# Graph network on 50,000 nodes: the join merged into the last node step, half-size one-hots in the sort, the back scan inside the gather

## The chip, the cores and the metric

The kernel runs on one core of a Trainium2 chip. The metric is the time of one execution on the device, in microseconds (us). Five engines work on their own instruction streams and meet at semaphores: TensorE (PE in the profile, its weight loads PEld), VectorE (DVE), ScalarE (ACT), GpSimd (POOL) and SyncE (SP). SyncE issues the plain DMAs here, GpSimd the indirect ones.

## The reference

A graph network in two parts, on tables of 50,000 rows of 48 numbers, with 50,000 edges (src, dst).

```python
h = _ln(h + agg / tot[:, None], gn, bn)
for i in range(L):                                  # L = 4
    Q = _ln(h @ Wq[i], gq[i], bq[i]); K = _ln(h @ Wk[i], gk[i], bk[i])
    score = (Q[src] * K[dst]).sum(-1) + 0.1 * (edge_attr * Q[src][:, :40]).sum(-1) + logm[dst]
    alpha = ...                                     # softmax of score over the edges of one src
    aggi = segment_sum(alpha[:, None] * (h[dst] @ Wm[i]), src)
    z = concatenate([h, aggi], -1) @ Wu[i]
    z = where(z > 0, z, 0.01 * z)
    h = _ln(h + z, go[i], bo[i])
x = _layernorm(x + h)                               # the join
x = _layernorm(x + two_graph_convolutions(x, src, dst))
```

## The kernel before

The program is a chain of blocks. Each has one instruction stream per engine, and a barrier of all engines ends it, so no work of one block overlaps the next. Edges are first sorted by src (`sort_edges`); from then on all tables stand in the order of the sorted edges, with a node's row at one of them. A table has 392 rows on each of 128 partitions, and blocks walk it in 28 chunks of CH = 14.

Sort (`sort_edges`). For each chunk ScalarE turns a row of low digits (`lo_row`, broadcast to all partitions by a DMA at L685) into transposed one-hots: `turn(n, part)` squares the difference (L721) and takes 1 minus it, cut at zero (L725), 1792 elements at a time, in 4 parts. Between these it copies the running table of counts out of PSUM, `snapshot(b)` (L734), which TensorE needs before it may add the next two rows of edges (L832) and look up two rows (L840). VectorE turns the look-ups into `slot_i` (L802), and GpSimd scatters the payload by it (L851). SyncE's queue holds, in this order for each chunk, the load of `lo_row`, of the keys, a wait for the scatters of a chunk, and the payload load two chunks ahead.

Per layer there are seven blocks: weights; `qk_step` (Q into the SBUF table G, K into the table k_h_rows beside h); `segment_scan` backwards, which spreads Q from a node's last edge to all its edges; `edge_step`, where GpSimd gathers K and h by dst (L1671) into two buffers and VectorE makes the scores (L1696 to L1704), with ScalarE copying the h part into G (L1684); the softmax; a forward `segment_scan`; and `node_step("layer")`. In layers 0 and 1 VectorE and TensorE also rank half a sort of the pairs inside `edge_step` (`pairs_rank`), and GpSimd scatters those pairs in later blocks (L973).

A back scan (`scan_columns`) is 48 scans of 392 elements (L992), a turn of the carries through TensorE, and 48 multiply-adds (L1017) that add the carries.

`node_step("layer")` per chunk: `head` (L1350) writes the aggregate beside h, TensorE transposes (L1496), ScalarE copies (L1455), TensorE multiplies (L1509), ScalarE makes the leaky part (L1460), `begin` (L1372, L1373, L1387, L1388) adds and centres, ScalarE squares (L1479), `variance` (L1394), ScalarE's root (L1482), `finish` (L1404, L1411 to L1413) writes bufC, which SyncE stores. `node_step("join")` runs after the last layer: it loads x from slot_rows and h from k_h_rows, adds (L1385), norms (L1387 to L1409), and GpSimd scatters each row to its node's place (L1320). VectorE works on two halves of a chunk in turn (`Halves`), so that one half's result is awaited behind the other half.

## Time and profile before

| | us |
|---|---|
| median of the runs | 10425.05 |
| lowest and highest of three | 10417.58, 10437.82 |
| the profiled execution | 10406.97 |
| its span in the trace | 10405.3 |
| GpSimd busy | 5615.5 |
| VectorE busy | 5394.4 |
| TensorE's granted clock, share of full speed | 0.595 |

The profiled execution is one run, 18 us below the median; durations are taken from it. Since barriers separate the blocks, the span is read block by block, and the busy share of the whole says little of any one of them.

### The profile page before, as it was taken

Reading aid. Unit: us, or ns where it says so; the run is one execution under the profiler, and the core shown is the slowest. Engines: PE = TensorE matmul, PEld = TensorE weight load, DVE = VectorE, ACT = ScalarE, POOL = GpSimd, SP = SyncE. Lnnn points to the kernel's source line nnn. Section 1 sums busy time; section 2 is a strip of 40 time slices with the busy share of each in tenths; the row PEclk is TensorE's granted clock in tenths of the full one; section 3 lists DMA queues with packets and bytes.
Section 4 is the critical chain, followed back from the end, with each engine's and each line's share of the span. In section 5 each row is a group of like instructions: output and inputs, shape, how many; then the busy total and the mean of one; then the engine's idle time right before and its main releaser. Section 6 shows DMA issues by size and latency. Waiting matters only on the chain. (4 is left out here: it accounts for less than half of the span.)

```text
span 10405.3 us, 83397 instructions
## 1 busy us (share of the span) xinstructions
PE 3644.6 (35%) x18993; PEld 2866.0 (28%) x18993; DVE 5394.4 (52%) x14229; ACT 1601.6 (15%) x2816; POOL 5615.5 (54%) x5506
## 2 busy tenths in 40 slices
PE   7661774812343463434620066000700001420044
PEld 3551552502211452114620065000700001420044
DVE  8665554376777667786663486536822003100333
ACT  1440111312100231002310034000300000100011
POOL 1651777710276764767637500473077673767376
PEclk9785775555666566665655557555555555555555
DMA  1331224224221242212422124121331112221233
GB/s 49 106 107 51 78 80 67 51 36 81 58 52 37 39 74 58 51 36 41 76 53 51 36 54 92 36 52 25 72 64 44 17 20 62 60 40 20 59 67 71
DMA packets 1742964, 577.79 MB, mean 56 GB/s; under 512 B 1635222, under 2 KB 1675686, under 8 KB 1742246
## 3 DMA queue, kind: packets, MB, share of 16 engines
q1 hardware_dynamic: 1567014, 407.49, 18.2%
q0 software_dynamic: 175744, 168.14, 8.6%
q14 instruction: 148, 1.21, 0.0%
q8 instruction: 58, 0.95, 0.0%
HBM read 396.28 MB, written 178.90 MB: 55 GB/s over the span
## 5 line engine op out<-in xcount | busy, mean ns | idle before, releaser
L1671 POOL DMA_INDIRECT bufA<-k_h_rows,far_idx x1568 | 1617.2, 1031 | 2075.9 <-PEq L1651 815.8
L1310 POOL DMA_INDIRECT bufA<-scanned_rows,end_idx x784 | 757.0, 966 | 495.0 <-issue 248.7
L1496 PE MATMUL psw<-ident,hz 128*96 128x128 f32 x2352 | 527.8, 416 | 1167.2 <-DVEq L1354 1166.8
L1022 PE MATMUL psm<-ident,col 128*49 128x128 f32 (+2 forms) x12 | 5.2, 432 | 2352.6 <-DVEq L1001 2352.6
L1509 PEld LDWEIGHTS psm<-wz,xT 96*128 96x128 f32 x4704 | 803.7, 269 | 60.8 <-issue 60.1
L1509 PE MATMUL psm<-wz,xT 96*128 96x48 f32 x4704 | 811.9, 350 | 21.9 <-ACT xT L1455 20.9
L997 DVE TENSOR_TENSOR_SCAN G<-same_prev,G 128x392 f32 x343 | 297.7, 947 | 1006.2 <-PEq L110 1006.2
L1496 PEld LDWEIGHTS psw<-ident,hz 128*96 128x96 f32 x2352 | 445.7, 198 | 1202.9 <-issue 1182.4
L1022 PEld LDWEIGHTS psm<-ident,col 128*49 128x49 f32 (+2 forms) x12 | 1.7, 139 | 2354.4 <-DVEq L1001 2354.4
L851 POOL DMA_INDIRECT edges_by_src<-G,slot_i x392 | 381.9, 974 | 451.1 <-DVE slot_i L802 332.2
L1699 DVE TENSOR_TENSOR bufA<-bufA,gb 128x672 f32<-128x672 f32 x112 | 96.7, 864 | 923.5 <-DMA bufA<-k_h_rows,far_idx 923.5
L1455 ACT COPY xT<-psw 96x512 f32<-96x512 f32 (+1 forms) x672 | 318.8, 534 | 1667.0 <-PE psw L1496 1647.9
L973 POOL DMA_INDIRECT edges_by_dst<-pair,pos_i x392 | 443.5, 1131 | 206.4 <-issue 126.8
L973 POOL DMA_INDIRECT half_sorted<-pair,pos_i x392 | 443.0, 1130 | 205.8 <-issue 126.1
L501 POOL DMA_INDIRECT slot_rows<-G,slot_i x392 | 406.8, 1038 | 147.7 <-issue 122.6
L938 PE MATMUL psm<-bufD,upto_b 128*128 128x256 bf16 x782 | 267.4, 342 | 588.6 <-DVE farf L952 568.3
L1673 POOL DMA_INDIRECT bufC<-x_rows,far_idx x392 | 369.9, 944 | 176.0 <-issue 124.5
L1320 POOL DMA_INDIRECT x_rows<-bufC,node_i x392 | 385.1, 982 | 145.1 <-issue 123.5
L1684 ACT COPY G<-bufA 128x672 f32 x112 | 84.3, 753 | 2436.9 <-DVEq L1705 2436.9
L1347 DVE TENSOR_TENSOR hz<-bufA,has 128x384 f32<-128x384 f32 x112 | 52.0, 505 | 780.1 <-DMA bufA<-scanned_rows,end_idx 780.1
L1673 POOL DMA_INDIRECT bufC<-y_rows,far_idx x392 | 369.8, 943 | 142.9 <-issue 124.2
L1108 PE MATMUL psm<-ident,col 128*1 128x128 f32 x16 | 4.1, 407 | 1194.5 <-DVEq L1075 1194.5
(362 smaller groups left out, 11713.3 us busy)
## 6 DMA issues: line engine op xcount, KB each, us to landing
k_h_rows<-bufC SPq DMA_DIRECT2D x252, 336.0 KB
hz<-k_h_rows SPq DMA_DIRECT2D x224, 336.0 KB
bufD<-edges_by_src SPq DMA_DIRECT2D x140, 280.0 KB
hz<-low_digits_by_tile SPq DMA_DIRECT2D x28, 896.0 KB
hz<-keys_by_tile SPq DMA_DIRECT2D x28, 896.0 KB, 8.0
bufA<-k_h_rows,far_idx POOLq DMA_INDIRECT x1568
scanned_rows<-G SPq DMA_DIRECT2D x2, 9604.0 KB
hz<-slot_rows SPq DMA_DIRECT2D x56, 336.0 KB
```

The lines of the kernel that those rows point to most:

```text
L501: pool.indirect_dma_start(d_slot[:, :], bass.IndirectOffsetOnAxis(ap=slot_i[:, at:at + 1], axis=0), slot_row[n % 2][:, t, :], None).then_i ...
L851: pool.indirect_dma_start(d_edges[:, :], bass.IndirectOffsetOnAxis(ap=slot_i[:, at:at + 1], axis=0), pay[:, b, t, :], None).then_inc(sc[b] ...
L938: pe.matmul(behind, upto_b[:], pair_oh[:, (n - 1) % 4], **more)
L973: pool.indirect_dma_start(table[:, :], bass.IndirectOffsetOnAxis(ap=pair_at[:, t:t + 1], axis=0), pair[:, t, :], None).then_inc(s["o_sc"], 16)
L997: v.tensor_tensor_scan(g, same[:], g, 0.0, ALU.mult, ALU.add).then_inc(s["s_scan"], 1)
L1310: pool.indirect_dma_start(bufA[:, b, t, 0:HC], None, d_seg[:, :], bass.IndirectOffsetOnAxis(ap=end_idx[:, at:at + 1], axis=0)).then_inc(g[ ...
L1320: pool.indirect_dma_start(table_out[:, :], bass.IndirectOffsetOnAxis(ap=node_i[:, at:at + 1], axis=0), bufC[:, b, t, :], None).then_inc(st ...
L1455: act.copy(xT[:, q * 512:q * 512 + k * P], psw[0:2 * H, q, 0:k * P]).then_inc(s["u_cp"], 1)
L1496: last = pe.transpose(psw[0:2 * H, q, (t % 4) * P:(t % 4 + 1) * P], hz[:, b, t, :], ident[:])
L1509: done = pe.matmul(psm[:, 2 * (b % 2) + t // 8, (t % 8) * 64:(t % 8) * 64 + H], xT[:, t * P:(t + 1) * P], wz[:], start=True, stop=True)
L1671: pool.indirect_dma_start(bufA[:, b, t, :], None, d_kh[:, :], far).then_inc(g[b], 16)
L1673: pool.indirect_dma_start(bufC[:, b, t, :], None, table[:, :], far).then_inc(g[b], 16)
```

## The change

There are three edits. First, in the sort each one-hot operation works on 896 elements instead of 1792, in 8 parts instead of 4: a part follows each of a chunk's seven snapshots, and the last is followed by two. Second, `segment_scan(H, back=True)` is gone as a block: its scans, carries and multiply-adds stand at the start of `edge_step`, where GpSimd begins its gathers at once, into six buffers instead of two (`landing`); VectorE's and ScalarE's loops there are written out. In layer 1 the digits of the pairs move along. Third, `node_step("join")` is gone. The last layer's node step is `node_step("final")`, written out over its 28 chunks: after `finish(n)` VectorE adds x and centres (`begin2`), ScalarE squares and takes the root (`second`), VectorE sums the squares (`variance2`) and scales into bufC (`finish2`) one step later, and GpSimd scatters from there. x is loaded into bufD beside h, and a chunk's buffers are freed for the next loads by `finish2`. The last layer's h is no longer stored.

```diff
                     def turn(n, part):
 
-                        g, buf = part % 2, lo_T[:, n % 2]
+                        g, half, buf = part // 2 % 2, slice(part % 2 * (CH // 2 * P), (part % 2 + 1) * (CH // 2 * P)), lo_T[:, n % 2]
                         if part == 0:
                             if n >= 2:
                                 act.wait_ge(s["r_look"], (n - 1) * CH)
                             act.wait_ge(s["r_lo"], (n + 1) * 16)
-                        if part < 2:
-                            link(act.activation(buf[:, g], lo_row, ACT.Square, bias=minus[:, g:g + 1]))
-                            if part == 1:
+                        if part < 4:
+                            link(act.activation(buf[:, g, half], lo_row[:, half], ACT.Square, bias=minus[:, g:g + 1]))
+                            if part == 3:
                                 act.sem_inc(s["r_square"], 1)
                         else:
-                            link(act.activation(buf[:, g], buf[:, g], ACT.Relu, bias=1.0, scale=-1.0))
-                            if part == 3:
+                            link(act.activation(buf[:, g, half], buf[:, g, half], ACT.Relu, bias=1.0, scale=-1.0))
+                            if part == 7:
                                 act.sem_inc(s["r_turned"], 1)
 
...
-                    for part in range(4):
+                    for part in range(8):
                         turn(0, part)
                     for n in range(NCH):
                         for k in range(CH // 2):
                             snapshot(n * (CH // 2) + k)
-                            if n + 1 < NCH and k < 4:
+                            if n + 1 < NCH:
                                 turn(n + 1, k)
+                                if k == CH // 2 - 1:
+                                    turn(n + 1, 7)
...
+            final = mode == "final"
+            leaky = mode in ("layer", "final")
+            product = mode in ("layer", "final", "conv", "last")
             fetched = mode in ("conv", "last")
             n_ld = 16 * (1 + (table_add is not None))
-            n_st = 16 * (CH if mode == "join" else 1)
+            n_st = 16 * (CH if final else 1)
...
@@ -1402,6 +1403,11 @@
                         if norm:
                             v.wait_ge(s["u_root"], n + 1)
                             both(lambda q: v.reciprocal(root[:, rows[q]], root[:, rows[q]]))
+                        if final:
+                            both(lambda q: v.tensor_tensor(y[q], y[q], bc(root[:, rows[q]], H), ALU.mult))
+                            both(lambda q: v.tensor_tensor(y[q], y[q], bcm(gb[:, gain, :], size[q]), ALU.mult))
+                            both(lambda q: v.tensor_tensor(y[q], y[q], bcm(gb[:, gain + 1, :], size[q]), ALU.add))
+                            return
...
+                    total2, var2 = rank[:, 0], rank[:, 1]
+
+                    def begin2(n):
+
+                        y2 = [tmps[:, n % 2, r, H:2 * H] for r in rows]
+                        both(lambda q: v.tensor_tensor(y2[q], y_of(n)[q], bufD[:, n % RING, rows[q]], ALU.add))
+                        both(lambda q: v.tensor_reduce(total2[:, rows[q]], y2[q], AX.X, ALU.add))
+                        both(lambda q: v.scalar_tensor_tensor(y2[q], bc(total2[:, rows[q]], H), -1.0 / H, y2[q], ALU.mult, ALU.add))
+                        both.join()
+                        v.sem_inc(s["u_centred2"], 1)
+
+                    def variance2(n):
+                        v.wait_ge(s["u_sq2"], n + 1)
+                        both(lambda q: v.tensor_reduce(var2[:, rows[q]], bufA[:, 0, rows[q], 0:H], AX.X, ALU.add))
+                        both.join()
+                        v.sem_inc(s["u_var2"], 1)
+
+                    def finish2(n):
+
+                        y2 = [tmps[:, n % 2, r, H:2 * H] for r in rows]
+                        root2, to = digf[:, n % 2], bufC[:, n % 2]
+                        v.wait_ge(s["u_root2"], n + 1)
+                        both(lambda q: v.reciprocal(root2[:, rows[q]], root2[:, rows[q]]))
+                        v.wait_ge(st[n % 2], n // 2 * n_st + START)
+                        both(lambda q: v.tensor_tensor(to[:, rows[q]], y2[q], bc(root2[:, rows[q]], H), ALU.mult))
+                        both.join()
+                        v.sem_inc(s["u_done"], 1)
...
                     def step(it, last):
                         both.restart()
                         for b in range(RING):
-                            if fetched:
+                            if near:
                                 later(head, it, b + 2, last)
                             later(begin, it, b + 1, last)
-                            if not fetched:
+                            if not near:
                                 later(head, it, b + 3, last)
+                            n = it * RING + b
+                            if final and n:
+                                variance2(n - 1)
                             if norm:
                                 later(variance, it, b + 1, last)
+                            if final and n:
+                                finish2(n - 1)
                             finish(it, b)
-                    steps(v, step, ST)
+                            if final:
+                                begin2(n)
+                    if final:
+                        for it in range(ST):
+                            step(it, it == ST - 1)
+                        variance2(NCH - 1)
+                        finish2(NCH - 1)
+                    else:
+                        steps(v, step, ST)
...
-                            if mode == "layer" and not (last and b + 1 == RING):
+                            if leaky and not (last and b + 1 == RING):
                                 leak(n + 1, b + 1)
                             if product and not (last and b + 2 >= RING):
                                 copy(n + 2)
-                    steps(act, step, ST)
+                            if final and n:
+                                second(n - 1)
+
+                    def second(n):
+
+                        act.wait_ge(s["u_centred2"], n + 1)
+                        link(act.activation(bufA[:, 0, :, 0:H], tmps[:, n % 2, :, H:2 * H], ACT.Square))
+                        act.sem_inc(s["u_sq2"], 1)
+                        act.wait_ge(s["u_var2"], n + 1)
+                        link(act.activation(digf[:, n % 2], rank[:, 1], ACT.Sqrt, bias=eps[:], scale=1.0 / H))
+                        act.sem_inc(s["u_root2"], 1)
+                    if final:
+                        for it in range(ST):
+                            step(it, it == ST - 1)
+                        second(NCH - 1)
+                    else:
+                        steps(act, step, ST)
...
+        def edge_step(table=None, half=None, digits=None):
+
+
+            s = phase(nc, ["e_ld0", "e_ld1", "e_g0", "e_g1", "e_g2", "e_g3", "e_g4", "e_g5", "e_chain", "o_ld", *PAIR_SEMS, *SCAN], ["e_done", "e_cp"])
             scored = table is None
+            SLOTS = 6 if scored else 2
+            ld, g = [s["e_ld0"], s["e_ld1"]], [s[f"e_g{n}"] for n in range(SLOTS)]
+            landing = [bufA[:, 0], bufA[:, 1], hz[:, 0], hz[:, 1], hz[:, 2], hz[:, 3]]
             with nc.Block() as block:
...
-                        b = n % 2
-                        if n >= 2:
-                            pool.wait_ge(s["e_cp"], n - 1 + START)
+                        b = n % SLOTS
+                        if n >= SLOTS:
+                            pool.wait_ge(s["e_cp"], n - SLOTS + 1 + START)
                         for t in range(CH):
                             at = n * CH + t
                             far = bass.IndirectOffsetOnAxis(ap=far_idx[:, at:at + 1], axis=0)
                             if scored:
-                                pool.indirect_dma_start(bufA[:, b, t, :], None, d_kh[:, :], far).then_inc(g[b], 16)
+                                pool.indirect_dma_start(landing[b][:, t, :], None, d_kh[:, :], far).then_inc(g[b], 16)
...
                 def _(act):
-                    with act.Fori(0, IT) as it:
-                        for b in range(2):
-                            n = it * 2 + b
-                            act.wait_ge(g[b], (it + 1) * (16 * CH))
-                            if scored:
-                                act.wait_ge(s["e_done"], n + 1 + START)
-                            rows = bufA[:, b, :, H:2 * H] if scored else bufC[:, b]
-                            act.copy(G[:, bass.ds(n * CH, CH), 0:H], rows).then_inc(s["e_cp"], 1)
+                    for n in range(NCH):
+                        b = n % SLOTS
+                        act.wait_ge(g[b], (n // SLOTS + 1) * (16 * CH))
+                        if scored:
+                            act.wait_ge(s["e_done"], n + 1 + START)
+                        rows = landing[b][:, :, H:2 * H] if scored else bufC[:, b]
+                        act.copy(G[:, n * CH:(n + 1) * CH, 0:H], rows).then_inc(s["e_cp"], 1)
 
...
+                    scan_columns(v, s, H, True)
+                    v.wait_ge(s["s_fix"], H)
+                    if digits is not None:
+                        pairs_digits(v, s, digits)
+
+                    def scores(at, b, slot, landed, loaded):
+
+                        q_row, k_row, k_part = tmp[:, :, H:2 * H], landing[slot][:, :, 0:H], landing[slot][:, :, 0:RBF]
...
-                        v.wait_ge(g[b], landed)
...
+                if scored:
                     @block.tensor
                     def _(pe):
-                        pairs_products(pe, s, half)
+                        scan_carries(pe, s, H)
+                        if half is not None:
+                            pe.wait_ge(s["s_dve"], 3)
+                            pairs_products(pe, s, half)
...
-            segment_scan(H, back=True, digits=1 if layer == 1 else None)
-            edge_step(half=half)
+            edge_step(half=half, digits=1 if layer == 1 else None)
             softmax_weights()
             segment_scan(HC, part=None if half is None else (half, 0, SCAN_END))
-            node_step("layer", d_h, d_h, gain=4, part=None if half is None else (half, SCAN_END, NODE_END))
-        node_step("join", d_slot, d_x1, table_add=d_h)
+            if layer < LAYERS - 1:
+                node_step("layer", d_h, d_h, gain=4, part=None if half is None else (half, SCAN_END, NODE_END))
+            else:
+                node_step("final", d_h, d_x1, table_add=d_slot, gain=4)
```

ScalarE in the sort, one chunk, before (L721 and L725 one-hots, L734 snapshot):

```order
L721 ACTIVATE G<-hz,col 128x1792
L734 COPY G<-psw 128x392
L725 ACTIVATE G<-G 128x1792
L734 COPY G<-psw 128x392
L725 ACTIVATE G<-G 128x1792
L734 COPY G<-psw 128x392 x4
L721 ACTIVATE G<-hz,col 128x1792
L734 COPY G<-psw 128x392
L721 ACTIVATE G<-hz,col 128x1792
```

and after the change, where L721, L725 and L734 are the same operations:

```order
L721 ACTIVATE G<-hz,col 128x896
L734 COPY G<-psw 128x392
L721 ACTIVATE G<-hz,col 128x896
L734 COPY G<-psw 128x392
L721 ACTIVATE G<-hz,col 128x896
L734 COPY G<-psw 128x392
L721 ACTIVATE G<-hz,col 128x896
L734 COPY G<-psw 128x392
L725 ACTIVATE G<-G 128x896
L734 COPY G<-psw 128x392
L725 ACTIVATE G<-G 128x896
L734 COPY G<-psw 128x392
```

Each snapshot now has a half-size one-hot operation ahead of it, and the first squares are spread over four snapshots rather than two.

VectorE at the entry to the scores of layer 2, before, from the end of the back scan's last multiply-add (L1017) to the first chunk's scores (L1696 to L1704); L1031 ends the scan's block:

```order
L1017 SCALAR_TENSOR_TENSOR G<-trail,col,G 128x392
L1014 REGISTER_ALU
L1014 COMPARE_AND_BRANCH
L1031 UNCONDITIONAL_BRANCH
L1686 UNCONDITIONAL_BRANCH
L1707 UNCONDITIONAL_BRANCH
L61 ISA
L1696 ISA
L1696 TENSOR_TENSOR tmps<-G,gb 128x14x48
L1697 TENSOR_TENSOR tmps<-tmps,gb 128x14x48
L1698 ISA
L1699 TENSOR_TENSOR bufA<-bufA,gb 128x14x48
```

and after (L994 the 48 scans, which this list names SCALAR_TENSOR_TENSOR, L1001 to L1014 the carries; the 48 multiply-adds of L1019 and the scores, L1768 and on, follow in the same block):

```order
L1753 UNCONDITIONAL_BRANCH
L994 SCALAR_TENSOR_TENSOR G<-same_next,G 128x392 x48
L1001 COPY col<-G 128x48
L1002 COPY tmps<-trail 128x48
L1006 COPY row<-psm 48x128
L1007 COPY row<-psm 48x128
L1008 MEMSET row 48x128
L1010 SCALAR_TENSOR_TENSOR row<-row 48x127
L1014 COPY col<-psm 128x48
```

The scans now stand behind the start of the gather's block (L1753), and no block ends between them and the scores.

VectorE in the join before, one chunk (L1385 add, L1387 and L1388 centre, L1394 variance, L1404 and L1409 scale):

```order
L1385 TENSOR_TENSOR tmps<-hz,bufD 128x8x48
L1385 TENSOR_TENSOR tmps<-hz,bufD 128x6x48
L1387 TENSOR_REDUCE col<-tmps 128x8
L1387 TENSOR_REDUCE col<-tmps 128x6
L1388 SCALAR_TENSOR_TENSOR tmps<-col,tmps 128x8x48
L1388 SCALAR_TENSOR_TENSOR tmps<-col,tmps 128x6x48
L1394 TENSOR_REDUCE col<-tmp 128x8
L1394 TENSOR_REDUCE col<-tmp 128x6
L1404 RECIPROCAL col<-col 128x8
L1404 RECIPROCAL col<-col 128x6
L1409 TENSOR_TENSOR bufC<-tmps,col 128x384
L1409 TENSOR_TENSOR bufC<-tmps,col 128x288
```

and in the merged step after, from a chunk's second variance (L1436) through the next-but-one chunk's first (L1395) to the scaled output (L1447) and the start of the first norm's finish:

```order
L1436 TENSOR_REDUCE rank<-bufA 128x8
L1436 TENSOR_REDUCE rank<-bufA 128x6
L1395 TENSOR_REDUCE col<-tmp 128x8
L1395 TENSOR_REDUCE col<-tmp 128x6
L1445 RECIPROCAL digf<-digf 128x8
L1445 RECIPROCAL digf<-digf 128x6
L1447 TENSOR_TENSOR bufC<-tmps,digf 128x384
L1447 TENSOR_TENSOR bufC<-tmps,digf 128x288
L1405 RECIPROCAL col<-col 128x8
L1405 RECIPROCAL col<-col 128x6
L1407 TENSOR_TENSOR tmps<-tmps,col 128x8x48
L1407 TENSOR_TENSOR tmps<-tmps,col 128x6x48
```

The second norm of a chunk now stands a step behind its first norm, between `begin` and `finish` of later chunks; `begin2` (L1428 to L1430) ends the step.

## Rows read from the trace of the kernel before

**Rows 1.** Busy times of the page: engine, us, share of the span, instructions.
```profile
PE 3644.6 (35%) x18993; PEld 2866.0 (28%) x18993; DVE 5394.4 (52%) x14229; ACT 1601.6 (15%) x2816; POOL 5615.5 (54%) x5506
```

**Rows 2.** By stretch: length, busy PE, PEld, DVE, ACT, POOL, clock, DMA share, GB/s.
```profile
2696.80:2782.90 86.10, 0.96 (x3) 0.34 (x3) 83.59 (x103) 0.00 (x0) 0.00 (x0) 0.50 0.00 0
2782.90:3323.60 540.70, 231.73 (x1179) 100.68 (x1179) 401.79 (x1377) 21.07 (x28) 406.13 (x392) 0.68 0.26 51
3988.10:4075.50 87.40, 0.96 (x3) 0.33 (x3) 84.52 (x106) 0.00 (x0) 0.00 (x0) 0.50 0.02 5
5376.20:5914.00 537.80, 0.00 (x0) 0.00 (x0) 165.11 (x196) 21.08 (x28) 404.35 (x392) 0.50 0.26 51
7256.60:7539.00 282.40, 220.81 (x1176) 206.28 (x1176) 231.33 (x568) 108.06 (x226) 0.00 (x0) 0.58 0.37 68
7539.00:8076.70 537.70, 0.00 (x0) 0.00 (x0) 131.13 (x336) 30.12 (x57) 386.14 (x394) 0.50 0.25 54
3490.10:3794.20 304.10, 216.86 (x1176) 201.12 (x1176) 231.70 (x568) 108.16 (x226) 223.62 (x215) 0.59 0.37 64
```

**Rows 3.** GpSimd in order of time, under a back scan and a forward scan.
```profile
1650.32 1.50 POOL L1142 DMA_INDIRECT hz<-node_rows,far_idx  x1 [0.30 <-issue]
...
1683.47 24.73 POOL L1142 DMA_INDIRECT hz<-node_rows,far_idx  x1 [0.30 <-issue]
...
3406.47 38.92 POOL L973 DMA_INDIRECT half_sorted<-pair,pos_i  x1 [0.30 <-issue]
```

**Rows 4.** Waits in the gather of layer 0: total us, times, longest.
```profile
DVE bufA L1699 <- DMA bufA<-k_h_rows,far_idx: 117.3, 28, 7.9
...
POOL bufA L1671 <- issue: 124.4, 391, 2.1
```

**Rows 5.** Single lines: min, median, max ns; first and last start.
```profile
L1671 POOL DMA_INDIRECT bufA<-k_h_rows,far_idx x1568: 938/944/1622, 2784.0 to 7126.2; - x196
...
L1320 POOL DMA_INDIRECT x_rows<-bufC,node_i x392: 954/958/1356, 7562.8 to 8070.4; - x196
...
L851 POOL DMA_INDIRECT edges_by_src<-G,slot_i x392: 952/958/1227, 211.0 to 836.7; - x196
...
  DVE slot_i L802: 332.2, 21
```

**Rows 6.** Who waited for whom in the join.
```profile
DVE bufC L1409 <- DMA x_rows<-bufC,node_i: 268.6, 26, 16.3
...
DVE col L1394 <- DMA bufD<-k_h_rows: 68.0, 24, 3.2
```

**Rows 7.** VectorE, then TensorE, in order of time, node step of layer 3.
```profile
7270.30 0.92 DVE L1372 TENSOR_TENSOR tmp<-psm,tmp 128x384 f32<-128x384 f32 x2 [4.38 <-ACTq L1461]
7271.14 0.92 DVE L1373 TENSOR_TENSOR tmps<-tmp,hz 128x384 f32<-128x384 f32 x2
...
7277.57 0.92 DVE L1372 TENSOR_TENSOR tmp<-psm,tmp 128x384 f32<-128x384 f32 x2 [1.59 <-ACTq L1461]
...
7285.90 0.92 DVE L1413 TENSOR_TENSOR bufC<-tmps,gb 128x384 f32<-128x384 f32 x2
...
7263.02 3.17 PE L1496 MATMUL psw<-ident,hz 128*96 128x128 f32 x14 [48.91 <-DVEq L1354]
7266.01 3.24 PE L1509 MATMUL psm<-wz,xT 96*128 96x48 f32 x28
```

**Rows 8.** Order of time in the sort: start, us, instruction, wait before it.
```profile
500.07 0.17 DVE L802 CAST slot_i<-G 128x14 int32<-128x14 f32 x1
...
502.12 1.07 SPq L685 DMA_DIRECT2D hz<-low_digits_by_tile  x1
...
509.52 1.79 ACT L721 ACTIVATE G<-hz,col 128x1792 f32<-128x1792 f32 x1 [12.38 <-DMA hz<-low_digits_by_tile]
...
511.34 0.48 ACT L734 COPY G<-psw 128x392 f32<-128x392 f32 x1
```

More of the change, by code:

```diff
@@ L1279, in load @@
                             sp.dma_start(bufD[:, b], tiles(table_add)[:, at, 0:H]).then_inc(ld[b], 16)
-                    if mode != "join":
+                    if not final:
                         prime(sp, st)
@@ L1292, in step @@
                                 load(n + RING, b)
-                            if mode != "join":
+                            if not final:
                                 sp.dma_start(tiles(table_out)[:, bass.ds(n * CH, CH), :], bufC[:, b % 2]).then_inc(st[b % 2], 16)
@@ L1326, in _ @@
                     rows = [slice(0, 8), slice(8, CH)]
-                    if mode in ("first", "layer"):
+                    if mode in ("first", "layer", "final"):
                         total = G[:, :, H:HC].rearrange("p t a -> p (t a)")
@@ L1381, in begin @@
                                 both(lambda q: v.tensor_tensor(y[q], y[q], bufD[:, b, rows[q]], ALU.add))
-                        elif mode == "first":
+                        else:
                             both(lambda q: v.tensor_tensor(y[q], row[q], hz[:, b, rows[q], H:2 * H], ALU.add))
-                        else:
-                            both(lambda q: v.tensor_tensor(y[q], row[q], bufD[:, b, rows[q]], ALU.add))
                         if norm:
@@ L1464, in _ @@
                         copy(0)
-                    if mode == "layer":
+                    if leaky:
                         leak(0, 0)
```

48 lines of the change are left out of this document (21 added, 27 removed).

## The prediction

> **What bounds the kernel now.** I began with the busy times of the page: GpSimd is busy 5615 us and VectorE 5394 us of 10405 [rows 1]. Neither is near the span, and the chain that ended last covers only the last block, since every block ends in a barrier of all engines. So the kernel is a sum of some 47 blocks, and the question is what bounds each block that the change touches. I cut the span at the barriers and asked for busy times by stretch [rows 2]; the rows there come in the order: Q's back scan of layer 0, gather and scores of layer 0, the back scan of layer 1, gather and scores of layer 2, node step of layer 3, join, node step of layer 0.
>
> - Back scan: 86.1 us in layer 0 and 87.4 in layer 1; layers 2 and 3 repeat the first within 0.1. VectorE is busy 84 of them, GpSimd not at all.
> - Gather and scores: 540.7 us in layer 0 and 537.8 in layer 2, although VectorE works 402 us in the one and 165 in the other. GpSimd's 392 indirect DMAs take 406 and 404 us, so 1.034 us each. Between two of them lie 0.30 us [rows 3], 0.318 in the mean (124.4 us over 391, [rows 4]). 392 x (1.034 + 0.318) = 530: GpSimd bounds it in both layers, and VectorE waits 117.3 us for landings in layer 0 [rows 4]. The median is 0.944 us [rows 5]; the 0.09 above that, 36 us in a block, is what the score operations cost it.
> - Node step of layer 3: 282.4 us, GpSimd idle, VectorE busy 231. Join: 537.7 us with VectorE busy 131. There GpSimd's 392 scatters bound it: the first starts at 7562.8, the last at 8070.4, 1.298 us apart [rows 5], and VectorE waits 268.6 us for scatters to land and free bufC [rows 6].
> - Sort: the scatters run from 211.0 to 836.7 us, 22.3 us a chunk, where 14 x (0.958 + 0.30) = 17.6 would do, and GpSimd waits 332.2 us for slot_i [rows 5]. So something ahead of slot_i bounds it.
>
> **Part A, the join in the last node step.** It removes one block of 537.7 us and puts its 392 scatters under the node step's work. What is the pace of the merged block?
>
> GpSimd: a scatter is 0.958 us at the median [rows 5]. Beside the node step of layer 0 the 215 scatters took 223.6 us, 1.040 each [rows 2]: 17.7 us lost beside 231.7 us of VectorE work. The merged VectorE work is 231 + 131 = 362 us, so I take 17.7 x 362/231.7 = 27.7 us lost. 392 x 0.958 + 27.7 + 391 x 0.318 = 527 us, or 18.8 us a chunk. Bounds: 509 at the join's own cadence (392 x 1.298), and 543 if the loss doubles for half of the work (+16).
>
> VectorE: operations come in pairs of halves that overlap; the next pair starts 0.84 us after the last (7270.30 to 7271.14, [rows 7]). A merged step has 14 pairs (head 1, first norm 4 + 1 + 3, second norm 3 + 1 + 1) and two reciprocal pairs of 0.3: 12.4 us. Two waits for ScalarE come on top. variance2 is queued behind ScalarE's copies of the chunk after next, which wait for this step's head: 14 transposes 3.2 us [rows 7], a copy 0.5 and the second Square 0.75 (672 elements, by the line of part B), against four pairs, so about 1.5 us late. variance then waits for a square root and a Square, 1.3 us. With joins, some 16 us, below 18.8. TensorE needs 3.2 + 3.2 us a chunk [rows 7], and ScalarE's work is 108 + 30 us in all [rows 2]. So the scatter stays the bound, and VectorE's waits are hidden by 2.7 us a chunk. A load is issued when the chunk four ahead of it is finished, now in the middle of the following step; two pairs of loads landed 5.2 us after issue in the join (68.0 us waited over 24 heads, 2.8 us each [rows 6], that came 2.5 us of work after it), and 5.6 us of work lie between: hidden, barely.
>
> Start: the first chunk's begin is 13.7 us into the block and the second's 21.0, and the first chunk is finished at 30.2 [rows 7]. Its second norm comes a step later: begin2 2.6, head 1.0, begin 3.5, the waits and variances 4.7, finish2 1.2, so the first scatter stands at 43 us. End: 6.3 us from the last issue (8070.4) to the barrier at 8076.7, of which 1.3 is counted. Merged: 43 + 527 + 5 = 575, call it 576. Before: 282.4 + 537.7 = 820.1. **A: -244 us** (-262 at the join's cadence, -215 with the doubled loss and a start 13 us later).
>
> **Part B, half-size one-hots.** In the window shown slot_i of a chunk is cast at 500.07; the load of the row of low digits is issued at 502.12, after the scatters of an earlier chunk have landed and freed the payload load ahead of it in SP's queue; ScalarE waits for it until 509.52, then runs a Square of 1.79 us, and only at 511.34 the snapshot that TensorE waits for [rows 8]. So two chunks make a cycle: scatter, load, one-hots and blocks, slot_i, scatter. 626 us over 14 such pairs is 45 us. By the line through the Square (1.79 us, 1792 elements) and the snapshot (0.48 us, 392 elements) half of it, 896 elements, takes 0.96 us, so the first snapshot after the wait comes 0.82 us sooner; the later ones are mostly behind TensorE's products, with perhaps 0.2 us more. 13 cycles x 1.0 = **B: -13 us**. The four extra operations' fixed costs (4 x 0.11 us by that line) lie where ScalarE waits 12.38 us. Bounds: nothing, if TensorE hides it all, and -22 if every delay of a snapshot counts.
>
> **Part C, the back scan beside the gather.** It removes four blocks of 86 us and starts the gathers at once, six chunks deep. But GpSimd does not run freely beside the scan. The first-messages block shows exactly this mix, gathers under a back scan of 32 columns [rows 3]: beside the scans a DMA takes 1.43 us and the cadence is 1.73. Beside the second pass, the carries added by one multiply-add after another, one DMA lasts 24.73 us, the whole pass. The forward scan shows the same with 38.92 us for 49 columns [rows 3]. For 48 columns: 41.6 us of scans give 24 DMAs, 4 us of carries give 3, the last pass 2 or 3. Some 30 are done when the scan ends, which alone would take 30 x 1.25 = 37.5 us, so the scan costs the gather 86.2 - 37.5 = 48.7 us. The rest stays as it is: GpSimd goes on issuing, and the scores' cost of 36 us is only moved. VectorE needs 540.7 - 117.3 = 423 us without waits in layer 0, so 86 + 423 = 509, below 541 + 49 = 590: the gather remains the bound with the histogram work too. Gain per layer: scan block minus 48.7, so 37.4 + 38.7 + 37.5 + 37.5 = 151, **C: -151 us**. Bounds: 5.5 us more or less a layer (4 DMAs), so -129 to -173.
>
> The Trainium skill bears on this (SBUF — State Buffer, Who interferes with whom): VectorE and GpSimd share a port pair under an exclusive lock, and the loser blocks fully. The second pass agrees, with 24.73 and 38.92 us; the scans, with two SBUF inputs too, only stretch a DMA to 1.43. By full blocking in both passes C would be worth nothing. The same section says that a two-input tensor operation did not stall such DMAs; by that the gather would run on through all 86 us and C would be worth 344 us.
>
> **Sum.** -244 - 13 - 151 = -408 us. The profiled execution took 10407.0 us (span 10405.3) and so would take 9999; the median of the runs shown is 18 us above it, so 10425 - 408 = 10017, say 10018.
>
> **Rivals.**
> 1. VectorE bounds the merged block. If each step waits the full 5.2 us for its loads, it takes 16.1 + 5.2 = 21.3 us: 43 + 27 x 21.3 + 18 + 6 = 642, 66 more, total 10084. For it: only 0.4 us of slack before the head. Against: 2.7 us of slack in the pace. Chance 0.13.
> 2. The scan locks the gather out from beginning to end: C is 0, total 10168. For it the long DMA of the second pass; against it the sixteen DMAs at 1.43 us beside the scans. Chance 0.03.
> 3. The gather runs through the scan undisturbed: 344 instead of 151, total 9825. Both long DMAs speak against it. Chance 0.02.
> 4. Slower than before: the loads of the merged block. They are asked for late, and if a pair landed in 25 us rather than 5.2, since they share the queues with the scatters' packets, a step would last 16.1 + 25 - 5.6 = 35.5 us: 43 + 27 x 35.5 + 24 = 1026, total 10468. It decides from a step of 33.9 us, a landing of 23.4. The DMA engines are 25% busy in the join [rows 2], which speaks against it. Chance 0.02.
> 5. The gains are eaten elsewhere, within what can be told from no change. Chance 0.02.
>
> **How the numbers follow.** The forecast has 0.78. Its own range adds the bounds: 10425 - 457 = 9968 to 10425 - 344 = 10081; the first rival ends at 10084, so 9965 to 10095 holds what is wanted. A measurement of this kernel tells about 0.2%, 21 us, from no change. Faster holds the forecast and rivals 1 to 3: 0.96; within 0.2% 0.02; slower 0.02.
>
> **What would show it.** A: a merged block near 576 us, first scatter at about 43 us, GpSimd without gaps over 0.4 us afterwards, VectorE waiting in finish2 for scatters to land; wrong if GpSimd waits for finish2 each chunk. B: a sort block near 823 us instead of 835, with the load still waited for. C: four blocks of 585 to 590 us, DMAs of 1.43 us for 42 us and then one of about 38 us, and VectorE waiting for landings to the end; wrong if VectorE never waits, or if the long DMA spans the scans as well.

## The result and the profile after

The changed kernel took 10046.49 us (median of 4 runs, 10026.86 to 10048.28), the kernel before 10424.33 us beside it: ratio 0.9632, 95% interval 0.9615 to 0.9648, so 378 us less. The forecast of 10018 us was 28 us low, inside its range. The profiled execution is the fastest of the four, 10026.86 us; its span is 10024.9 us, 380.4 less than before.

The same cut at the barriers as before gives, block by block:

| block | before, us | after, us | difference | predicted |
|---|---|---|---|---|
| sort | 835.5 | 827.4 | -8.1 | B: -13 |
| back scan + gather, layer 0 | 626.8 | 584.1 | -42.7 | -37.4 |
| the same, layer 1 | 625.8 | 582.3 | -43.5 | -38.7 |
| the same, layer 2 | 624.0 | 591.2 | -32.8 | -37.5 |
| the same, layer 3 | 621.1 | 591.7 | -29.4 | -37.5 |
| last node step + join | 820.1 | 591.1 | -229.0 | A: -244 |

The four layers give C -148.4 (-151 predicted), and the three parts -385.5. The blocks that the edit doesn't touch differ by a few us either way and give 5 back.

Busy times of the page, then windows of the kernel after (length, busy PE, PEld, DVE, ACT, POOL, clock, DMA share, GB/s): sort, gather of layer 0, gather of layer 2, merged block. They answer to [rows 1, 2].

```profile
PE 3662.8 (37%) x18964; PEld 2902.0 (29%) x18993; DVE 5392.9 (54%) x14229; ACT 1623.3 (16%) x2927; POOL 5863.0 (58%) x5506
```

```profile
9.40:836.80 827.40, 558.74 (x3158) 419.67 (x3158) 580.35 (x3220) 304.20 (x423) 382.72 (x392) 0.84 0.31 86
2686.00:3270.10 584.10, 231.94 (x1182) 100.43 (x1182) 485.00 (x1480) 21.08 (x28) 453.60 (x392) 0.67 0.24 47
...
5200.30:5791.40 591.10, 0.96 (x3) 0.33 (x3) 248.44 (x299) 21.09 (x28) 460.95 (x392) 0.50 0.24 46
...
7106.30:7697.40 591.10, 221.97 (x1176) 215.09 (x1176) 360.23 (x904) 140.45 (x282) 416.96 (x394) 0.53 0.23 49
```

GpSimd's busy time in the gathers grew by some 50 us over [rows 2] with the same 392 DMAs. Where it went is seen in the order of time, GpSimd alone, gather of layer 0 after (start, us, instruction, wait before it):

```profile
2702.34 1.42 POOL L1739 DMA_INDIRECT bufA<-k_h_rows,far_idx  x1 [0.30 <-issue]
...
2729.55 0.94 POOL L1739 DMA_INDIRECT bufA<-k_h_rows,far_idx  x1 [0.30 <-issue]
...
2732.05 1.39 POOL L1739 DMA_INDIRECT bufA<-k_h_rows,far_idx  x1 [0.30 <-issue]
2733.74 1.36 POOL L1739 DMA_INDIRECT hz<-k_h_rows,far_idx  x1 [0.30 <-issue]
2735.40 37.35 POOL L1739 DMA_INDIRECT hz<-k_h_rows,far_idx  x1 [0.30 <-issue]
2773.06 0.95 POOL L1739 DMA_INDIRECT hz<-k_h_rows,far_idx  x1 [0.30 <-issue]
```

and VectorE in the same stretch:

```profile
2731.12 0.21 DVE L1014 COPY col<-psm 128x48 f32<-128x48 f32 x1 [0.49 <-PE psm L1027]
2731.68 40.24 DVE L1019 SCALAR_TENSOR_TENSOR G<-trail,col,G 128x392 f32 x48 [0.35 <-DVE col L1014]
2771.96 0.84 DVE L947 TENSOR_SCALAR bufD<-iota_b,keyf 128x256 bf16<-128x256 bf16 x3
```

This is what was forecast for C: DMAs of 1.43 us beside the scans (24 of them, the first 1.09), a few short ones beside the carries, and then one that lasts until the 48 multiply-adds are through, 37.35 us. 30 DMAs are issued in 86 us. In layer 2 the long one is the 29th and lasts 39.01 us.

The waits in the merged block (engine, what it waited for, total us, times, longest):

```profile
POOL x_rows L1324 <- issue: 123.5, 391, 1.8
DVE bufC L1447 <- DMA x_rows<-bufC,node_i: 91.0, 23, 10.5
POOL x_rows L1324 <- DVEq L1449: 43.8, 1, 43.8
DVE col L1395 <- ACTq L1528: 38.2, 28, 1.5
...
DVE rank L1436 <- ACTq L1544: 25.7, 27, 1.0
...
DVE hz L1354 <- DMA bufD<-slot_rows: 3.7, 4, 2.2
```

GpSimd waits once, for the first chunk (43.8), and from then on only its issue gaps stand between the scatters, 0.30 us each but for three of 1.7 us, behind every eighth chunk; VectorE waits 91.0 us in finish2 (L1447) for scatters that have yet to land. So the scatters bound the block. The first scatters in the order of time (the block begins at 7106.3):

```profile
7152.16 1.05 POOL L1324 DMA_INDIRECT x_rows<-bufC,node_i  x1 [43.79 <-DVEq L1449]
7153.51 1.01 POOL L1324 DMA_INDIRECT x_rows<-bufC,node_i  x1 [0.30 <-issue]
7154.82 1.34 POOL L1324 DMA_INDIRECT x_rows<-bufC,node_i  x1 [0.30 <-issue]
```

### The profile page after: what moved, and what is told of

Its sections match the earlier page's. It is cut to its first block and busy times, and to the rows that moved or that the text cites. A ratio compares the mean times of both kernels' runs of the same rounds, so it can differ in the third digit from the quotient of the medians.

```text
span 10024.9 us, 81983 instructions
## 1 busy us (share of the span) xinstructions
PE 3662.8 (37%) x18964; PEld 2902.0 (29%) x18993; DVE 5392.9 (54%) x14229; ACT 1623.3 (16%) x2927; POOL 5863.0 (58%) x5506
## 5 line engine op out<-in xcount | busy, mean ns | idle before, releaser
L1739 POOL DMA_INDIRECT bufA<-k_h_rows,far_idx x560 | 621.0, 1109 | 1407.7 <-POOLq L104 1238.3
L1739 POOL DMA_INDIRECT hz<-k_h_rows,far_idx x1008 | 1207.2, 1198 | 307.2 <-issue 307.2
L1324 POOL DMA_INDIRECT x_rows<-bufC,node_i x392 | 415.9, 1061 | 167.3 <-issue 123.5
L1771 DVE TENSOR_TENSOR hz<-hz,gb 128x672 f32<-128x672 f32 x72 | 61.8, 859 | 553.9 <-DMA hz<-k_h_rows,far_idx 553.6
```

Of the source, the lines that this page charges most:

```text
L1324: pool.indirect_dma_start(table_out[:, :], bass.IndirectOffsetOnAxis(ap=node_i[:, at:at + 1], axis=0), bufC[:, b, t, :], None).then_inc(st ...
L1739: pool.indirect_dma_start(landing[b][:, t, :], None, d_kh[:, :], far).then_inc(g[b], 16)
```

## The experiments

Every kernel is the changed one with one edit; the code cuts leave out what passes the new flag `apart` on. The times of the change, of the wait at each with a register, and of the same with the scans are medians of 4, 4 and 5 runs, the others single runs; each gather length is read from one trace. Where two kernels have the same gather code, its length differed by up to 2.6 us between traces. The gathers, compared by the length of their block; layers 1 and 3 lie within 2 us of layers 0 and 2:

| kernel | time, us | gather of layer 0 | gather of layer 2 |
|---|---|---|---|
| the change | 10046.49 | 584.1 | 591.2 |
| wait at each, one ahead | 10037.8 | 583.0 | 590.0 |
| wait at each eighth | 9934.81 | 572.4 | 579.2 |
| wait at each, constant | 9907.99 | 561.5 | 567.0 |
| wait at each, register | 9846.57 | 551.2 | 557.4 |
| the same, scans too | 9819.41 | 548.6 | 553.5 |
| two slots | 10110.22 | 605.5 | 599.8 |
| scan first | 10165.29 | 621.6 | 625.5 |

**1. A wait behind each multiply-add.** What keeps GpSimd out for 37 us? Here every multiply-add waits for the one before it, in the gathers, in the forward scans that have scatters beside them and in the first messages.

```diff
 v.scalar_tensor_tensor(g, reach[:], col[:, bass.ds(it * some + n, 1)], g, ALU.mult, ALU.add).then_inc(s["s_fix"], 1)
+if apart:
+    v.wait_ge(s["s_fix"], it * some + n + 1)
```

> The changed kernel, but each multiply-add of the carries waits for the one before it to end, in the four back scans inside the gather, in the two forward scans beside scatters and in the first-messages block. Theory 1 (GpSimd is kept out because these multiply-adds run back to back, each starting 0.08 us before the last has ended; a gap of 0.03 us lets it in, as between the score operations, where a DMA takes 1.37 to 1.48 us): no DMA of 24 to 39 us is left; beside the pass a DMA comes every 1.75 us, some 26 of them; the pass itself takes 6 us longer; each gather block falls from 584 and 591 to about 557 and 564 us, each scan block with scatters from 133 to about 106, total about 180 us less (9,865). Theory 2 (the kind of operation keeps GpSimd out, gap or no gap): the long DMA stays, every block with a linked pass is 6 us longer at most, total about 10,050.

9846.57 us, ratio to the kernel before 0.9444 (0.9428 to 0.946). The gap between two multiply-adds is 0.15 us (0.44 at every eighth, where the loop turns), not the expected 0.03, and the pass takes 53.4 us instead of 40.2. GpSimd and VectorE in the order of time, in the pass of layer 0:

```profile
2725.41 0.94 POOL L1741 DMA_INDIRECT hz<-k_h_rows,far_idx  x1 [0.30 <-issue]
2725.52 6.39 DVE L1019 SCALAR_TENSOR_TENSOR G<-trail,col,G 128x392 f32 x6 [0.46 <-DVE G L1019]
2726.66 0.94 POOL L1741 DMA_INDIRECT hz<-k_h_rows,far_idx  x1 [0.30 <-issue]
2727.90 1.55 POOL L1741 DMA_INDIRECT hz<-k_h_rows,far_idx  x1 [0.30 <-issue]
```

The long DMA is gone: 38 DMAs of 0.94 to 1.6 us start in the pass, where 3 did and 26 were expected. The forward scans with scatters fall from 133.1 to 104 us, the first messages from 566.3 to 550.6. A slower VectorE makes the kernel 200 us faster: between the two traces the gathers give 131 us, the two forward scans 59, the first messages 16.

**2. Is it the gap or the queue?** The wait opens a gap, and it also keeps later multiply-adds from standing ready. Three kernels separate the two. The first waits only at the first of eight (`if apart and n == 0`). The others write the pass out and wait on constants: for the one before, or, one ahead, for the one before that (`if n >= 2`, `n - 1`).

```diff
+for n in range(width):
+    g = G[:, :, n]
+    if n >= 1:
+        v.wait_ge(s["s_fix"], n - 0)
+    v.scalar_tensor_tensor(g, reach[:], col[:, n:n + 1], g, ALU.mult, ALU.add).then_inc(s["s_fix"], 1)
```

> The change, with a wait for the multiply-add before only at the first of every eight in the carry passes (gathers, scans with scatters, first messages). Theory 1, that GpSimd's DMA gets its turn whenever VectorE leaves a gap and is kept out only while multiply-adds run back to back: a DMA started in a run of eight ends at the next gap, so DMAs of about 5 us (eight times 0.63) one after the other, 7 or 8 of them in a pass of some 42 us in place of one of 38 us; the gather gains some 5 us against the 584.1 and 591.2 of the change, to about 579 and 586. Theory 2, that one gap sets GpSimd free for the rest of the pass: the gather falls to the 551 and 557 of the run with a wait at each. Theory 3, that a gap of one in eight is too rare to be hit: one DMA of about 38 us and 584 and 591 unchanged.

> The change, with the carry multiply-adds written out and each waiting for the one before by a constant instead of a register's value, so that the gap between them should be some 0.03 us in place of 0.15, and a pass of 64 takes about 43 us in place of 52. Theory 1, that any gap lets GpSimd in: DMAs of about 1.1 to 1.4 us in the pass, some 28 of them, VectorE's pass 9 us shorter, and the gathers at 548 to 558 as in the run with register waits (551.2, 557.4), the whole near 9840. Rival, that the length of the gap matters: at 0.03 us a DMA of several us or the whole pass, and gathers between 565 and 590.

> The change, with the carry multiply-adds written out and each waiting for the one before the previous by a constant: they stay back to back, but none is handed to the engine more than one ahead. Theory 1, that GpSimd gets in only where VectorE leaves a gap: the DMA of about 38 us stays, gathers 584 and 591, the whole about 10046. Theory 2, that it is instructions without a wait, queued behind each other, that keep it out: DMAs of 1.1 to 1.6 us beside a pass of 40 us, gathers 545 to 557, the whole about 9830.

(These texts count 64 multiply-adds and 0.63 us each; there are 48, which start 0.84 us apart, 40 us in all.) The first of the three, gather of layer 0:

```profile
2738.95 6.76 DVE L1019 SCALAR_TENSOR_TENSOR G<-trail,col,G 128x392 f32 x8 [0.15 <-DVE G L1019]
2739.93 1.61 POOL L1741 DMA_INDIRECT hz<-k_h_rows,far_idx  x1 [0.30 <-issue]
2741.84 4.69 POOL L1741 DMA_INDIRECT hz<-k_h_rows,far_idx  x1 [0.30 <-issue]
2745.86 4.27 DVE L1019 SCALAR_TENSOR_TENSOR G<-trail,col,G 128x392 f32 x5 [0.15 <-DVE G L1019]
2746.84 1.60 POOL L1741 DMA_INDIRECT hz<-k_h_rows,far_idx  x1 [0.30 <-issue]
```

The second, with a wait at each by a constant:

```profile
2741.65 6.71 DVE L1021 SCALAR_TENSOR_TENSOR G<-trail,col,G 128x392 f32<-128x392 f32 x7
2742.74 1.64 POOL L1746 DMA_INDIRECT hz<-k_h_rows,far_idx  x1 [0.30 <-issue]
2744.69 1.61 POOL L1746 DMA_INDIRECT hz<-k_h_rows,far_idx  x1 [0.30 <-issue]
```

The third, one ahead:

```profile
2742.80 10.09 DVE L1021 SCALAR_TENSOR_TENSOR G<-trail,col,G 128x392 f32<-128x392 f32 x12 [0.16 <-DVE col L1014]
...
2744.86 1.36 POOL L1746 DMA_INDIRECT hz<-k_h_rows,far_idx  x1 [0.30 <-issue]
2746.53 37.23 POOL L1746 DMA_INDIRECT hz<-k_h_rows,far_idx  x1 [0.30 <-issue]
2784.07 0.94 POOL L1746 DMA_INDIRECT hz<-k_h_rows,far_idx  x1 [0.30 <-issue]
```

With one ahead at most two multiply-adds are in hand, they still overlap, and a DMA still lasts 37.23 us: it is the missing gap, not the queue. With a gap every 6.9 us each run of eight lets one DMA through in 1.6 us and catches the next, which ends 0.67 us after the gap (2741.84 + 4.69 against 2745.86). So 13 DMAs start in the pass, and the gather gains 12 us where 5 were expected, since I had counted one DMA a gap. With the constant the gap is 0.03 us (seven take 6.71 us, each 0.93), the DMAs last 1.62 us, one for two multiply-adds, 24 in the pass. The gap of 0.15 us gave 38. The result lies between the two texts: any gap ends the long DMA, as theory 1 had it, but 24 DMAs and 561.5 us are short of its 28 and 558, so a short gap gives less than a long one (551.2). The rival had the direction, but its DMAs of several us did not come.

**3. The scans too.** A wait behind each of the 48 back scans as well (the text says 64), with a register in the value that it waits for.

```diff
+with v.Fori(0, 1) as zero:
     for c in range(width):
         g = G[:, turn, c]
         v.tensor_tensor_scan(g, same[:, turn], g, 0.0, ALU.mult, ALU.add).then_inc(s["s_scan"], 1)
+        if apart:
+            v.wait_ge(s["s_scan"], zero + c + 1)
```

> The change, with the wait on a register's value behind each carry multiply-add as in the first experiment, and the same wait behind each of the 64 back scans in the gathers (and of the back scans in the first messages). Scans now run 0.15 us apart. Theory 1, that a DMA is long only where it must wait for a gap: the DMAs beside the scans fall from 1.43 us to about 1.1, their step from 1.73 to 1.40, VectorE's scans grow from 43 to about 53 us, which the gather's start hides; while the scans run GpSimd now does 38 DMAs in 53 us instead of 24 in 43 and 7 in the 10 after, so each gather gains 5 to 10 us against 551 and 557, the whole 20 to 40 us against 9847, near 9820. Rival, that scans yield at any rate and 1.43 us has another reason: DMAs stay at 1.43 us, gathers are 3 to 5 us longer, near 9860.

9819.41 us, ratio 0.9436 (0.9423 to 0.9449), the kernel before at 10406.8 beside it. The wait didn't open the gap that the text expected: 48 scans of 0.98 us take 49.1 us, with 0.03 us between two, not 0.15. Under the scans DMAs of 0.94 and 1.52 us alternate now:

```profile
2689.75 9.18 DVE L995 TENSOR_TENSOR_SCAN G<-same_next,G 128x392 f32<-128x392 f32 x9
...
2692.84 0.94 POOL L1744 DMA_INDIRECT bufA<-k_h_rows,far_idx  x1 [0.30 <-issue]
2694.08 1.52 POOL L1744 DMA_INDIRECT bufA<-k_h_rows,far_idx  x1 [0.30 <-issue]
2695.91 0.94 POOL L1744 DMA_INDIRECT bufA<-k_h_rows,far_idx  x1 [0.30 <-issue]
```

One is issued each 1.54 us, not 1.40, and a gather gains 0.5 to 5.5 us over experiment 1 instead of 5 to 10, 12.6 in all four: the direction held, with less than half the size, and scans 0.15 us apart were not tried. Most of the 27 us between the two times is not this edit's. The untouched sort was 7.5 us shorter here, the kernel before 26 us; the two ratios can't be told apart.

**4. Slots and overlap.** Two landing slots instead of six (`SLOTS = 2`), and then six, with GpSimd starting only after the back scan:

```diff
+if scored:
+    pool.wait_ge(s["s_fix"], H)
 for n in range(NCH):
```

> The changed kernel with two landing buffers for the gather instead of six. Theory 1 (the gather gets only 29 or 30 DMAs done before the carries' pass ends, and two buffers hold 28): nearly nothing is lost in the scan; GpSimd then waits for the first chunk's scores, 6 us in layers 2 and 3 (592 becomes 595 to 600) and 24 us in layers 0 and 1, where ranking comes first (584 becomes 600 to 610). Theory 2 (the depth of six is what lets the gather hide the scan): every gather block goes back to about 625 us.

> The change, but in the gather GpSimd waits for the last carry multiply-add before its first DMA: six landing slots stay, only the overlap of back scan and DMAs is undone. Theory 1, that the gain of the gathers is this overlap alone: gathers at the 627, 626, 624 and 621 us that scan and gather took together before, and all else as in the change, so near 10195. Rival, that the six slots bring part of it: gathers of 600 to 615.

With two slots GpSimd stands still after 28 DMAs (54.7 us in one wait in layer 0); layer 0 loses 21 us, layer 2 loses 8.6. With the overlap undone the gathers take 621.6, 619.8, 625.5 and 625.9 us. Against the change the overlap is worth 37.5, 37.5, 34.3 and 34.2 us, 143.5 of C's 148.4. (The two spans, 10163.4 and 10024.9 us, differ by 138.5; the other blocks were 5 us shorter here.) The rest is what the slots and the written-out loops do, against 626.8, 625.8, 624.0 and 621.1 before: 5 and 6 us gained in layers 0 and 1, 1.5 and 5 lost in layers 2 and 3. Windows of this kernel, gathers of layers 0 and 2:

```profile
2685.80:3307.40 621.60, 229.33 (x1182) 99.33 (x1182) 484.64 (x1480) 21.09 (x29) 406.10 (x392) 0.66 0.20 44
5273.50:5898.90 625.40, 0.96 (x3) 0.34 (x3) 248.99 (x299) 21.09 (x28) 410.27 (x392) 0.50 0.20 44
```

The written-out issue saves 5 us in every gather (0.305 us between DMAs, where [rows 4] had 0.318: three gaps of 2 us, behind every eighth chunk, are gone). The DMAs themselves take 406.10 us in layer 0, as in [rows 2], but 410.27 in layer 2, where it was 404.35, and that takes the saving back.

**5. Full-size one-hots.** The sort's `turn` as it was, four parts of 1792 elements, in the changed kernel.

```diff
-g, half, buf = part // 2 % 2, slice(part % 2 * (CH // 2 * P), (part % 2 + 1) * (CH // 2 * P)), lo_T[:, n % 2]
+g, buf = part % 2, lo_T[:, n % 2]
...
```

> The changed kernel with the sort's one-hots at full size again, as before. Theory 1 (the halves shorten the first snapshot after the wait for the row of low digits): the sort block returns from 827 to 835 us and nothing else moves, total +8. Theory 2 (the 8 us are what the block varies by from run to run): the sort block stays within 2 us of 827.

10060.04 us, the sort 837.3 us against 827.4, so 9.9 us by this pair. The size is less sure than that: the ten traces with half-size one-hots have sorts of 820.1 to 829.5 us, 826.2 in the mean, the two with full-size ones 835.5 and 837.3. B is real, 10 us in the mean, but single pairs of traces give 6 to 17.

**6. More work for VectorE in the merged block.** Two more pairs of reductions in each step, and in another kernel two more pairs of a two-input sum:

```diff
+both(lambda q: v.tensor_reduce(total2[:, rows[q]], y2[q], AX.X, ALU.add))
```

```diff
+both(lambda q: v.tensor_tensor(bufA[:, 1, rows[q], 0:H], y_of(n)[q], bufD[:, n % RING, rows[q]], ALU.add))
```

> The changed kernel with the second norm's row sums made three times: two pairs of reductions more in each of the 28 steps of the merged block, 1.65 us of VectorE work a step, each with a single input. Theory 1 (GpSimd's scatters bound the block, VectorE has 2 to 3 us of slack a step): the merged block stays at 591 us but for one to three us at its start, up to +10 if reductions lengthen scatters too. Theory 2 (VectorE's chain bounds it): 28 x 1.65 = 46 us more, 637.

> The change, with two more pairs of a two-input sum over half a row in each step of the merged block; the kernel's outputs are as before, the sums go to a buffer that is written again before it is read. VectorE's step grows from 15.94 us by four operations of about 0.36 us to 17.4. Theory 1, the scatters bound the merged block and each two-input operation beside them costs a scatter some 0.1 us: 27 times 2 to 4 times 0.1, so 5 to 11 us on the block's 591.1, scatters mean 1.07 to 1.09 us. Rival, VectorE bounds the block: plus 27 times 1.45, so 630. Rival, the scatters don't feel these operations: 591 unchanged.

10036.86 and 10043.54 us. The windows of the merged block, with the reductions and then with the sums:

```profile
7116.70:7708.60 591.90, 215.63 (x1176) 209.07 (x1176) 405.57 (x1016) 140.48 (x282) 417.90 (x394) 0.54 0.23 49
```

```profile
7116.20:7721.20 605.00, 220.71 (x1176) 213.81 (x1176) 407.16 (x1016) 140.45 (x282) 429.31 (x394) 0.53 0.22 48
```

Both add 112 operations and 45 to 47 us to VectorE's 360.23. Nine traces (the change and the kernels of experiments 1 to 5) have this block with the same code: it takes 590.1 to 596.2 us, its scatters 415.9 (the change) to 420.0. With the reductions the scatters take 416.8 us and the block 591.9, inside both ranges, so VectorE does not bound it. The sums lengthen the scatters to 428.2 us, 12.3 over the change and 8.2 over the highest of the nine, so 0.07 to 0.11 for each sum, and the block by 13.9 over the change, some more than the 5 to 11 expected and far from the 39 of a block bound by VectorE. The other 1.6 us is the first scatter, which waits 45.4 us instead of 43.8:

```profile
POOL x_rows L1324 <- DVEq L1451: 45.4, 1, 45.4
```

## Why the prediction was right

**The bounds** held in all three parts: the scatters bound the merged block (experiment 6, and the 91.0 us that VectorE waits for them), the DMAs the gathers (in experiments 1 and 3 VectorE is slowed and the block shrinks), and the sort follows the length of the first square behind the load of low digits (experiment 5).

**A, -244 predicted, -229 measured.** The mechanism held, three terms were small. The first scatter comes 45.9 us into the block (43 predicted), the scatters take 539.3 us from there (527), the tail is 5.9 (5). The largest mis-sized term is the scatters' loss to VectorE. The 416.96 us of the window hold two small DMAs, 1.08 us together, beside the scatters; 415.9 - 392 x 0.958 = 40 us, where the prediction had "17.7 x 362/231.7 = 27.7 us lost". That step scaled a loss by all of VectorE's busy time, and experiment 6 shows that it does not scale so: 45 us of reductions cost nothing that can be told from the spread, 47 us of two-input sums 8 to 12. That the kinds of operation in the merged step account for the missing 12 us is argued, not shown. The loads of x and h, "hidden, barely", made the first heads wait, 3.7 us in 4 waits with the longest 2.2; the other 24 didn't. That also buries the first rival, whose 5.2 us should have come with every step. But the later start is mostly not theirs: the first head stands 5.8 us into the block, 5.3 in the node step before. The rest is TensorE's clock. The prediction took the first begin, at 13.7 us, from [rows 7], where the first chunk's 28 products (L1509) took 3.24 us. TensorE alone, and then a window over the products (the columns are those above):

```profile
7113.19 3.20 PE L1560 MATMUL psw<-ident,hz 128*96 128x128 f32 x14 [49.23 <-DVEq L1357]
7116.18 6.05 PE L1573 MATMUL psm<-wz,xT 96*128 96x48 f32 x28
```

```profile
7116.20:7122.20 6.00, 6.00 (x30) 6.00 (x30) 0.00 (x0) 0.65 (x2) 0.00 (x0) 0.50 0.92 151
```

In the changed kernel they took 6.05 us at a granted clock of 0.50 (1.2 GHz, the lower level), there 3.24 at 0.99 (2.4 GHz); in both TensorE had been idle for 49 us and then transposed for 3.2. The first begin came at 17.0 us. Of the nine traces with this code three had the clock at 0.86 to 0.93 over the products, and their first scatter comes at 43.0 to 43.4 us; six had 0.50, and it comes at 45.9 to 47.3. So the 43 us hold where the clock has risen by then; no run here tells what decides it. VectorE's step was 15.9 us (16.1 predicted).

**B, -13 predicted, -10 measured** (9.9 in experiment 5, 8.1 between the two traces, with the spread given there). In the sort after, in the order of time, and to be read against [rows 8]:

```profile
507.43 1.04 ACT L721 ACTIVATE G<-hz,col 128x896 f32<-128x896 f32 x1 [12.43 <-DMA hz<-low_digits_by_tile]
...
508.50 0.48 ACT L734 COPY G<-psw 128x392 f32<-128x392 f32 x1
```

The square behind the wait is 0.75 us shorter (1.79 to 1.04), and 13 cycles of it make 9.8 us, the size of what was measured. The line through two rows had given 0.96 us for the half, so 0.82 saved, and "perhaps 0.2 us more" for the later snapshots did not come.

**C, -151 predicted, -148 measured,** by steps that held nearly row by row: 1.43 us beside the scans, 29 or 30 DMAs by the end of the scan, one of 37 to 39 us. "The rest stays as it is" held less well: it hides the 5 us gained by the written-out issue in every gather and the longer DMAs of layers 2 and 3, and the long DMA comes one earlier there (by chance: in experiment 5, with the same gather, it is one earlier in layers 0, 1 and 2 and not in layer 3). These nearly cancel over four layers, so the sum is better than its parts, and that is luck.

The result speaks to the rule of the Trainium skill that the prediction weighed (SBUF — State Buffer, Who interferes with whom). By full blocking C was worth nothing. Experiment 4, where the overlap is undone, shows that case: 241.5 us under the kernel before (10165.29 against 10406.8 beside it), where the prediction had 257 (10168 against 10425). The change itself was 378 us under. Full blocking is seen in the multiply-adds, over a whole run of them and not only one instruction, and not in the scans, with two SBUF inputs too. That a two-input tensor operation did not stall such DMAs holds at most for short ones: each of experiment 6, 0.4 us of VectorE's busy time, cost the scatters 0.07 to 0.11 us. A long one stalls them. In the first messages, in every kernel here, VectorE multiplies two SBUF inputs in one instruction of 12,544 elements, and one DMA lasts as long (the changed kernel; before it is the same, 13.22 and 12.95 us):

```profile
1626.75 13.22 DVE L1218 TENSOR_TENSOR G<-G,is_end 128x12544 f32<-128x12544 f32 x1
1627.84 12.95 POOL L1144 DMA_INDIRECT hz<-node_rows,far_idx  x1 [0.30 <-issue]
```

It ends 0.82 us after the instruction. So it takes no run of instructions and no multiply-add to keep a DMA out. The same section says that a reduction doesn't contend, and the 112 of experiment 6 agree: with them the scatters took 416.8 us, within the spread.

Rivals 2 and 3 fell with the DMAs of 1.43 and of 37 us, rival 4 with the 3.7 us of waits for loads, rival 5 with the ratio. What none of them had: the long DMA is no price of the overlap, but of 48 multiply-adds without a gap. I took the long DMA, "one of about 38 us", from the rows as given, and 131 us lay in it in the gathers, 200 in the kernel.

**Open.** Scans 0.87 us apart and 0.95 us long let a DMA through in 1.43 us, multiply-adds 0.84 us apart and 0.94 us long do not, and yet the first one or two DMAs of a pass end (1.39 and 1.36 us at 2732.05 and 2733.74), and one in each run of eight (experiment 2), before one is caught. No run here tells why. Nor was a gap put into the long multiplication of the first messages, by cutting it in pieces.

## What to carry to other kernels

When a run of short instructions on one engine keeps another engine out, try a gap inside the run before moving the two apart: here a wait that made each of VectorE's passes of 48 multiply-adds 13 us longer gave 200 us in all, since GpSimd was the bound beside it. To cost such a conflict, count the operations by kind (one or two inputs from SBUF, back to back or apart), not the busy time of the engine. When two blocks are merged, work out the pace of each engine a chunk; the slowest of them and the start of the first chunk make the new block.

## What the runs showed of the hardware

- An indirect DMA that GpSimd starts in a run of multiply-adds (two inputs from SBUF) without gaps ends only with the run: 37.35, 39.01 and 37.23 us. The first one or two of a run get through, in 1.2 to 1.6 us. With a gap of 0.15 us every 6.9 us the caught one ends 0.67 us after the gap.
- One multiplication of two SBUF inputs, 12,544 elements and 13.22 us long, keeps a DMA out for 12.95 us.
- The length of the gap counts for multiply-adds: 0.03 us at each gives DMAs of 1.62 us, 0.15 us (0.44 at every eighth) gives 0.94 us with some of 1.55.
- Scans without gaps stretch a DMA from 0.94 to 1.43 us, no more; 0.03 us apart they leave 0.94 and 1.52 us in turn.
- 112 reductions beside 392 scatters cost them nothing that can be told from the spread of 4 us, 112 two-input sums 8 to 12 us.
- After 49 us of idle time and 3.2 us of transposes TensorE's 28 products ran at a granted clock of 0.50 in some traces (6.05 us) and of 0.86 to 0.99 in others (3.24 to 3.72 us).
